# One tile of eight by products with the whole table, turns of four groups written out, experts on one bank with streamed weights

## The diff under test

Five tiles, one in each "turn" of four groups (eight tiles), are no longer gathered. TensorE multiplies the tile's 128 queries with all 16,384 down rows, in two halves of 64 x 128 rows (`d_x`), ScalarE takes the gelu of all, VectorE builds one-hot rows of the picked pairs, TensorE makes of them the weight of each table row for each query (`d_w`), VectorE multiplies it in (`d_weigh`), and TensorE multiplies with all up rows (`d_o`). Its picks are made in step D after those of the gathered tile beside it. At the start the down half of the table is turned on TensorE and stored in DRAM. Experts use one bank, the dense tile the other; expert weights are loaded again for each expert, two at a time. After the last turn the experts use both banks, with the weights of six experts kept in the room of the dense tile, and three steps run without a gather. The steps D, E, F, G of a turn have the order of each engine's work written out, without a loop.

```diff
+TURNS = GROUPS // 4
+HALF = EXP // 2
+CH = 4
+NCH = HALF // CH
+ROUND = 8
-EO = 4
+EO = 2
...
+            step(0, "R", None, None)
+            step(0, "N", (0, REST), None)
...
+            for R in range(1, TURNS - 1):
+                turn_steps(step, R, True)
+            turn_steps(step, TURNS - 1, False)
+            n = 4 * TURNS
+            step(TURNS, "1", (n, NB), (n - 1, n, NB))
+            step(TURNS, "2", (n + 1, NB), (n, n - 2, NB))
+            step(TURNS, "3", None, (n + 1, n + 1, NB))
...
-            gather(0, 1, N, True)
-            with pool.Fori(1, GROUPS + 1) as g:
-                gather(g * 2 - 1, 0, 128, False)
-                gather(g * 2, 1, 128, False)
+            gather(0, 0, 1, N, True)
+            gather(1, 1, 0, 128, False)
+            gather(2, 2, 1, 128, False)
+            for R in range(TURNS):
+                gather(R * 7 + 3, R * 8 + 3, 2, 128, False)
+                gather(R * 7 + 4, R * 8 + 4, 0, 128, False)
+                gather(R * 7 + 5, R * 8 + 6, 1, 128, False)
+                gather(R * 7 + 6, R * 8 + 7, 0, 128, False)
+                gather(R * 7 + 7, R * 8 + 8, 1, 128, False)
+                gather(R * 7 + 8, R * 8 + 9, 0, 128, False)
+                gather(R * 7 + 9, R * 8 + 10, 1, 128, False)
...
+            def expert_pe(g, nb, i, both):
...
+                to = X[i % 2] if both else X[0]
+                kept = both and e > 1
+                wa = wk[:, e - 2, 0:HID] if kept else w1_b[:, e % 2, :]
...
+                    pe.wait_ge(x_out, g * USES + i - (1 if both and 0 < i < USES - 1 and not (g == 4 * TURNS - 1 and i == 2) else 0))
...
+            def table_turns():
...
+                for c in range(2 * NCH):
+                    pe.wait_ge(rows_in[c % 8], c // 8 * 16 + 16)
+                    if c >= 2:
+                        pe.wait_ge(rows_out, c - 1)
+                    for q in range(CH):
+                        ins = pe.transpose(X[c % 2][:, q * EXP:q * EXP + EXP], gs[:, 4 * (c % 8) + q, :], ident[:])
+                    ins.then_inc(rows_ps, 1)
...
+            def d_x(R, half, lo, hi):
...
+                    pe.wait_ge(d_tab[c % 4], loads(R, half, c))
+                    for q in range(CH):
+                        ins = mm(X[1][:, q * 128:q * 128 + 128], tb[:, c % 4, q, :], qd[:], start=True, stop=True)
+                    ins.then_inc(d_used, 1)
+            def d_w(R, half, lo, hi):
...
+                    for p in range(ROUND // 2):
+                        ins = mm(o[:, 2 * p:2 * p + 2, :], hot1[:, r % 2, p, :], hot2[:, r % 2, p, :, :], start=True, stop=True)
+                    ins.then_inc(d_ps, 1)
+            def d_o(R, half, lo, hi):
...
+                        ins = mm(X[1][:, 0:D], gs[:, i, :], tb[:, c % 4, q, :], start=(i == 0), stop=(i == HALF - 1))
+                    ins.then_inc(d_used, 1)
...
+            def d_gelu(R, half, lo, hi):
...
+                    act.activation(gs[:, c * CH:c * CH + CH, :].rearrange("p a n -> p (a n)"), X[1][:, :], ACT.Gelu_apprx_tanh)\
+                        .then_inc(d_act, 1)
...
+                        act.dma_start(tb[:, c % 4, :, :].rearrange("p a d -> p (a d)"), turned[i * D:i * D + D, :]).then_inc(d_tab[c % 4], 16)
...
+                if not (isinstance(g, int) and g >= 4 * TURNS - 1):
+                    f = (e + 2) % E
+                    act.dma_start(w1_b[:, e % 2, :], w1[:, f * HID:f * HID + HID]).then_inc(w_in[e % 2], 16)
...
+            def d_spots(R, half, r):
...
+                tt(eq, iota[:, half * HALF:half * HALF + HALF].unsqueeze(1).to_broadcast(shape2),
+                   cols[:, 1, m].unsqueeze(2).to_broadcast(shape2), ALU.is_equal).then_inc(d_eq, 1)
+                tt(hot1[:, r % 2, :, :], iota.unsqueeze(1).to_broadcast(shape1),
+                   cols[:, 0, m].unsqueeze(2).to_broadcast(shape1), ALU.is_equal)
...
+            def d_weigh(R, half, r):
+                dve.wait_ge(d_ps, R * 33 + half * 16 + r + 2)
+                g = gs[:, :, r * ROUND:r * ROUND + ROUND]
+                tt(g, g, X[1][:, :].rearrange("p (i n) -> p i n", n=ROUND), ALU.mult).then_inc(d_dve, 1)
```

More of the change, by code:

```diff
@@ L162, in tower @@
         acc = sb("acc", [D, NB, N])
-        S = [bank("bank_s0"), bank("bank_s1")]
+        gs = sb("gs", [128, HALF, 128])
+        tb = sb("tb", [128, 4, CH, D])
+        hot1 = sb("hot1", [128, 2, ROUND // 2, EXP])
+        hot2 = sb("hot2", [128, 2, ROUND // 2, 2, HALF])
+        pick = sb("pick", [128, 3, HEADS * TOPK])
+        cols = sb("cols", [128, 2, 64])
+        own = sb("own", [128, 2, 64])
+        qd = sb("qd", [D, 128])
+        wk = gs[:].rearrange("p i n -> p (i n)")[:, 0:(E - 2) * 2 * HID].rearrange("p (e h) -> p e h", e=E - 2)
+        turned = nc.dram_tensor("turned", [2 * NCH * D, CH * EXP], F32, kind="Internal").ap()
+        A = [bank("bank_s0"), bank("bank_s1")]
         U = bank("bank_u")
@@ L215, in tower @@
         t_h2 = sem("t_h2")
-        unpacked = sem("unpacked")
+        unpacked = [sem(f"unpacked{j}") for j in range(2)]
+        unpacked_d = sem("unpacked_d")
+        rows_in = [sem(f"rows_in{c}") for c in range(8)]
+        rows_ps = sem("rows_ps")
+        rows_out = sem("rows_out")
+        rows_kept = [sem(f"rows_kept{c}") for c in range(8)]
+        d_pick = sem("d_pick")
+        d_tab = [sem(f"d_tab{c}") for c in range(4)]
+        d_used = sem("d_used")
+        d_ps = sem("d_ps")
+        d_act = sem("d_act")
+        d_eq = sem("d_eq")
+        d_hot = sem("d_hot")
+        d_dve = sem("d_dve")
+        w_in = [sem(f"w_in{e}") for e in range(2)]
+        w_kept = [sem(f"w_kept{e}") for e in range(2, E)]
         l_dve = sem("l_dve")
@@ L315, in end, with order @@
                 assert self.n == self.per, (self.s, self.n, self.per)
[L317 to L328, removed]
+        def order(R, k):
+            return {"R": 0, "N": 1}[k] if k in "RN" else R * 4 + 2 + "DEFG".index(k) if k in "DEFG" else 4 * TURNS + 1 + int(k)
@@ new lines, in units @@
+        def units(R, k):
+            if k == "R":
+                return {5 + u: (0, u, 1, N) for u in range(UNITS)}
+            if k == "D":
+                return {2 + 2 * u: (R * 7 + 3, u, 2, 128) for u in range(UNITS)}
+            if k in "NEFG":
+                t = 1 if k == "N" else R * 7 + 4 + 2 * "EFG".index(k)
+                here = {1 + u: (t, u, 0, 128) for u in range(UNITS)}
+                here.update({5 + u: (t + 1, u, 1, 128) for u in range(UNITS)})
+                return here
+            return {}
@@ new lines, in second, with following, chunk, loads @@
+        def second(R, k):
+            s = order(R, k)
+            return None if k not in "NDEFG" else (2 * s, 0 if k == "D" else 1, 1)
+        def following(R, k, more):
+            s = order(R, k)
+            if not more or k not in "RNDEFG":
+                return None
+            return (2 * s + 1, s + 1, 1, 2) if k in "NG" else (2 * s + 1, s + 1, 0, 0)
+        def chunk(R, half, c):
+            return R * (4 * NCH) + half * 2 * NCH + c
+        def loads(R, half, c):
+            return (R * NCH + (half * NCH // 2 + c // 4 + 1)) * 16
@@ L355, in pack, with unpack, up_rows, down_rows @@
                     sp.dma_start(h1p[p:p + n, j, :], h1[r:r + n, b, :]).then_inc(packed, 16)
-            def unpack(g, j, nb):
-                sp.wait_ge(t_h2, 2 * g + j)
+            def unpack(dst, src, j, done):
                 a = 128 - N
[L362 to L372, removed]
+                for b, r, n, p in ([(0, 0, N, 0), (1, 0, a, N)] if j == 0 else [(1, a, N - a, 0), (2, 0, N, N - a)]):
+                    sp.dma_start(dst[r:r + n, b, :], src[p:p + n, :]).then_inc(done, 16)
+            def up_rows(R, half, c):
+                i = half * HALF + c * CH
+                sp.dma_start(tb[:, c % 4, :, :], table.rearrange("(a b) w -> a b w", b=EXP)[:, i:i + CH, D:ROW]).then_inc(d_tab[c % 4], 16)
+            def down_rows(half, c):
+                i = half * NCH + c
+                sp.dma_start(tb[:, c % 4, :, :].rearrange("p a d -> p (a d)"), turned[i * D:i * D + D, :]).then_inc(d_tab[c % 4], 16)
+            def feed(R, half, lo, hi):
+                for c in range(lo, hi):
+                    sp.wait_ge(d_used, chunk(R, half, NCH + c) + 1)
+                    if c + 4 < NCH:
+                        up_rows(R, half, c + 4)
+                    elif not (half == 1 and isinstance(R, int) and R == TURNS - 1):
+                        down_rows(1 - half, c + 4 - NCH)
+            def store(m, g, nb):
+                sp.wait_ge(m_acc, m * E + E)
                 sp.sem_inc(carried)
@@ L387, in _ @@
                 sp.dma_start(dst, src).then_inc(loaded, 16)
+            for c in range(8):
+                table_rows(c)
             pack(0, REST)
[L389 to L397, removed]
@@ L415, in _, with step, load, pack_rows @@
-            run_steps(sp, step)
+            sp.wait_ge(setup_cb, 1)
+            for c in range(3):
```

(172 more changed lines are left out.)

2442 lines of the change are left out of this document (1998 added, 444 removed).

## The program it belongs to

```python
qh = (q_tok @ Wq.T + bq).reshape(-1, H, 2, HALF)
sub_scores = jnp.einsum('nhcf,hcef->nhce', qh, keys)           # 8 heads x 2 x 128 keys
s, idx = jax.lax.top_k(sub_scores, K)                          # 8 of 128, twice a head
all_scores = (s[:, :, 0, :, None] + s[:, :, 1, None, :]).reshape(-1, H, K * K)
all_idx = (idx[:, :, 0, :, None] * E + idx[:, :, 1, None, :]).reshape(-1, H, K * K)
best_s, best_pos = jax.lax.top_k(all_scores, K)                # 8 of 64 pairs
indices = jnp.take_along_axis(all_idx, best_pos, axis=-1)
x = jax.nn.gelu(jnp.einsum('nd,nhkd->nhk', q_tok, w_down_embed[indices]))
out = jnp.einsum('nhk,nhkd->nd', x * jax.nn.softmax(best_s, axis=-1), w_up_embed[indices])
...
h1 = gelu(einsum('bsd,edh->ebsh', x, w1) + b1);  eo = gelu(einsum('ebsh,eho->ebso', h1, w2) + b2)
return einsum('ebso,be->bso', eo, g)                            # g: two gates of eight per batch
```

## Where the time went without the edit

| what | value |
|---|---|
| median of 3 runs | 3658.17 us (3654.13 to 3659.03) |
| the profiled execution's own time | 3653.67 us |
| its span | 3651.9 us |
| mean granted clock of TensorE | 0.808 |
| busy: PE, DVE, ACT, POOL | 2653.3 (73%), 2136.9 (59%), 1984.1 (54%), 2628.6 us (72%) |
| chain that ended last | POOL 54%, issue 19%, PE 19%, ACT 4%, DVE 3%, DMA 1% |

### Its profile

The page is one execution under the profiler, slowest core; times in us unless marked ns, Lnnn a source line. Parts: engine busy times, 40 slices in busy tenths (PEclk is TensorE's granted clock), DMA queues, the critical chain, the costliest instruction groups (busy, mean ns, idle before and its releaser), DMA issues.

```text
span 3651.9 us, 49810 instructions
## 1 busy us (share of the span) xinstructions
PE 2653.3 (73%) x10589; PEld 1673.9 (46%) x10631; DVE 2136.9 (59%) x13273; ACT 1984.1 (54%) x5053; POOL 2628.6 (72%) x2772
## 2 busy tenths in 40 slices
PE   4455768777776877677787777768776777777588
PEld 2132545454454545445454444545444454544366
DVE  4345565565666555666656566666655666665543
ACT  1334465555556565555656555565655556565554
POOL 3777777777777777777777777777777777777740
PEclk7567788877888887888888878888888888888788
DMA  3233343343434344343434434343443433343420
GB/s 99 81 107 108 107 109 107 110 110 107 111 106 111 106 111 111 108 110 106 110 106 111 109 108 110 107 110 106 111 107 112 110 107 110 106 110 106 107 66 3
DMA packets 155456, 379.63 MB, mean 104 GB/s; under 512 B 50602, under 2 KB 66860, under 8 KB 154924
## 3 DMA queue, kind: packets, MB, share of 16 engines
q0 software_dynamic: 135168, 358.12, 36.2%
q1 hardware_dynamic: 20012, 19.10, 1.7%
HBM read 368.62 MB, written 2.79 MB: 102 GB/s over the span
## 4 chain that ended last, share of the span: by engine, by line
POOL 54%; issue 19%; PE 19%; ACT 4%; DVE 3%; DMA 1%; POOLq 0%; SPq 0%; DVEq 0%; ACTq 0%
POOL ring L456 54%; PE bank_u L533 4%; PE bank_x L679 3%; PE bank_x L675 2%; PE bank_s L524 2%; PE bank_l L617 2%; PE bank_l L609 2%; ACT ring L860 2%; PE bank_l L605 2%; DVE ring L1214 1%; DMA ring<-in_table_dram,idx 1%; PE bank_l L571 1%; ACT ht L921 1%; PE bank_l L584 1%; ACT vx L809 0%
## 5 line engine op out<-in xcount | busy, mean ns | idle before, releaser
L456 POOL DMA_INDIRECT ring<-in_table_dram,idx x2752 | 2626.2, 954 | 892.0 <-issue 887.1
L1214 DVE CUSTOM_DVE_ANT_0 ring<-ring,bank_q 128x128 f32<-128x128 f32 (+1 forms) x2752 | 587.2, 283 | 729.8 <-DMA ring<-in_table_dram,idx 665.0
L860 ACT ACTIVATE ring<-ring,vu 128x128 f32<-128x128 f32 (+1 forms) x2752 | 820.8, 388 | 85.0 <-DVE vu L1220 85.0
L533 PE MATMUL bank_u<-ring,ident 128*128 128x512 f32 (+1 forms) x1376 | 740.9, 688 | 104.5 <-ACT ring L860 104.5
L675 PE MATMUL bank_x<-z3t,w_s 128*128 128x255 f32 (+1 forms) x1408 | 437.3, 445 | 198.1 <-ACT ht L921 198.1
L921 ACT ACTIVATE ht<-bank_x,b_s 128x255 f32<-128x255 f32 (+1 forms) x704 | 289.9, 464 | 421.5 <-PE bank_x L675 419.9
L533 PEld LDWEIGHTS bank_u<-ring,ident 128*128 128x128 f32 (+1 forms) x1376 | 304.8, 227 | 444.6 <-issue 318.2
L675 PEld LDWEIGHTS bank_x<-z3t,w_s 128*128 128x128 f32 x1408 | 293.9, 221 | 303.7 <-ACT ht L921 221.4
L679 PE MATMUL bank_x<-ht,w_s 128*128 128x255 f32 (+1 forms) x1408 | 359.7, 401 | 21.9 <-ACT ht L921 21.9
L679 PEld LDWEIGHTS bank_x<-ht,w_s 128*128 128x128 f32 x1408 | 281.2, 206 | 78.2 <-ACT ht L921 37.8
L524 PE MATMUL bank_s<-ck,qt_s 128*128 128x512 f32 (+1 forms) x344 | 257.8, 842 | 21.8 <-ACT qt_s L809 13.3
(11 more groups left out here) (197 smaller groups left out, 3572.6 us busy)
## 6 DMA issues: line engine op xcount, KB each, us to landing
ring<-in_table_dram,idx POOLq DMA_INDIRECT x2752
w_s<-in_w_dram SPq DMA_DIRECT2D x2, 2048.0 KB
x_s<-in_xg_dram SPq DMA_DIRECT2D x21, 191.2 KB, 4.1
out_dram<-acc SPq DMA_DIRECT2D x21, 127.5 KB
h1p<-h SPq DMA_DIRECT2D x43, 42.5 KB
h<-h2p SPq DMA_DIRECT2D x43, 42.5 KB
ring<-in_pq_w_dram SPq DMA_DIRECT2D x1, 512.0 KB, 4.1
ring<-in_pkeys_dram SPq DMA_DIRECT2D x1, 512.0 KB, 4.0
```

The lines of the kernel that those rows point to most:

```text
L456: pool.indirect_dma_start(ring[0:rows, u, k, :], None, table, bass.IndirectOffsetOnAxis(ap=idx[0:rows, j, c:c + 1], axis=0)).then_inc(gath ...
L533: ins = mm(U[0:rows, :], ident[0:rows, 0:rows], ring[0:rows, u, 4 * c:4 * c + 4, D:ROW], start=(u == 0 and c == 0), stop=(u == UNITS - 1 a ...
L860: ins = act.activation(up, up, ACT.Copy, scale=vu[0:rows, u, k:k + 1])
L1214: ins = dve.tensor_tensor_reduce(w, w, qrep[r, j, :], 1.0, 0.0, ALU.mult, ALU.add, xu[r, k:k + 1])
```

## Timing with the edit

New time over old: 0.9656, so faster.

The kernel after takes 3527.28 us (median of 8 runs, 3520.98 to 3540.13), beside 3654.09 us for the kernel before on the same chip (3650.91 to 3659.59). The ratio is 0.9656, with a 95% interval of 0.9641 to 0.9671: faster by 127 us. The profiled execution has a span of 3532.8 us and a mean granted clock of 0.879 (0.808 before).

A forecast was written before the change was run, and what follows sets the result against it. GpSimd's gather issuing bounds the old kernel, TensorE just above GpSimd's floor the new turns: 3658 - 402 = 3256 us, plus 165 for the turns and 80 for start and end, gives 3501; predicted 3500 us, between 3370 and 3700.

The forecast's parts named there:

- 320 gathers fewer: On GpSimd: 5 of 43 tiles taken off, gathers of 1.255 us each, 402 us less, leaving 3256 us.
- A turn (four steps, seven gathered tiles) at 595 us: In the steady turns: 595 us each, 33 over GpSimd's floor, so 5 x 33 = 165 us come back.
- 570 us of work in a turn: On TensorE, per turn: 491 x 642/655, less 17 us of sums, plus 106 us of dense products.
- GpSimd's floor of 562: On GpSimd, per turn: issuing the gathers of seven tiles at 80.3 us each, down from 642 us for eight.
- 106 forecast: On TensorE, per dense tile: 384 products of 128x128, each two records of 0.1375 us, take 106 us.
- ScalarE has room, though table loads may come: On ScalarE: room is left, though 32 dense gelus a turn between experts' gelus can add table loads of 1.28 us each.
- The strongest way to the other side: In the turns: TensorE's waits don't overlap, a turn takes 650 us, the kernel 3776 us; chance of slower 0.20.
- 40 us at the start: At the start: table turned on TensorE before tile 1 is chosen, with only tile 0 (about 80 us) to gather; 40 us allowed.
- 40 us at the end: At the end: one group more runs with no gather beside it; 40 us more allowed.
- the 92 of the row that the forecast read: At the end: the old end took 92 us with GpSimd idle.

## Looking back

### Why the prediction was right in its time, and wrong in one of its reasons

The forecast was 3500 us, and the kernel takes 3527. The main cause of the gain is the one forecast: GpSimd's issuing set the pace of the kernel before (887 us of its idle time were issuing, 5 a wait for another engine), and 320 gathers fewer take 401.6 us off. 119 us of the span are left of that: the 35 tiles that the turns still gather take 187.7 us more than at the old pace (2999.3 us beside 2811.6), 83.0 us come back behind the last gather and 11.8 at the start.

*A turn (four steps, seven gathered tiles) at 595 us.* The size was right (600 on average), the reason wrong. The forecast took TensorE for the new bound: 570 us of work in a turn beside GpSimd's floor of 562, with waits on top. Its work came as priced (110.6 us of dense products, 106 forecast), but the granted clock, for which the forecast counted nothing, rose from 0.83 to 0.90 in the steady stretch, and TensorE was busy for 531 of 603 us. With three of four dense products left out the kernel took 3551 us, not less, and GpSimd's wait for picked indices, 151 us in all and the largest part of the 187.7, stayed at 144. So TensorE's work was not the bound of the whole turn; that step of the argument failed.

By the waits, what holds the turn is one of its four steps, step D, and the chain of work in it that goes through four engines, each of which works in the order written. Step D runs one gathered tile (80 us of gathers), where the others run two (160 us), but the whole chain from the layer norm to the next group's picks lies in it, and GpSimd can't go on without these picks. In the third turn, by VectorE's timeline, the joint norm waits for a copy that stands behind a transfer, the adding of the linear attention's output waits 16 us for TensorE, and the indices are out 101 us after the step's one tile began to be gathered (1512.3 to 1613.8 us), the last 20 us of them in VectorE's picking itself:

```profile
1539.36 0.68 DVE L2462 BATCH_NORM_STATS2 st<-h2d 85x6 f32<-85x128 f32 x3 [7.29 <-ACT h L1624]
...
1578.65 0.55 DVE L2504 TENSOR_TENSOR h<-bank_s,h 85x384 f32<-85x384 f32 x1 [16.21 <-PE bank_s L715]
...
1613.80 0.22 DVE L2581 SCALAR_TENSOR_TENSOR idx<-found 128x64 uint32<-128x64 f32 x1
```

In between TensorE is not idle but at other work. These are its rows between the gram (L691) and the output (L714) of that group, which wait in line behind experts, dense products and attention; the values (L701) are done at 1561, and ScalarE copies them at 1569.9:

```profile
1545.41 1.65 PE L691 MATMUL bank_s<-gv 85*128 85x128 f32 x6
...
1559.44 0.83 PE L701 MATMUL bank_s<-wv_s,mixed 128*128 128x128 f32 x6
...
1571.16 0.81 PE L708 MATMUL bank_s<-gv,wth_s 128*128 128x384 f32 x2
...
1576.34 0.38 PE L714 MATMUL bank_s<-mixed 128*85 128x128 f32 x2
```

That the order has a part in the wait is shown from two sides, with no work taken away. Moving two steps of that chain forward left 103 us of waits where 134 to 151 are seen with the order as it was, and the kernel took 3508 us. With the whole chain put first the wait ahead of that tile, 117 us in five turns, was gone altogether. But then the kernel took 3597 us: the ring's units came free too late (118 us of waits), and the picks behind were late by 20 us a turn. So that order only moved the time, and one that gives both sides theirs was not found here.

Load is not ruled out beside the order. From the start of step D's gathers to the end of the wait TensorE is busy for 366 of 421 us (four turns together) and ScalarE for 354. With the dense gelu from the experts' table and three of four dense products left out, 117 us of waits stayed and the kernel took 3514 us, a time that the intervals don't separate from the 3508 of the two steps moved. But that run freed ScalarE there (276 us) more than TensorE (338 us), whose clock fell. So a TensorE that is nearly full in this one step stays open as a cause, and so does how much of the 151 us can be had. Whether the experts' single bank costs time inside the turns was not tried.

*ScalarE has room, though table loads may come.* They came: 653 loads, beside 315 before. And it had room: with 212 us less of ScalarE's work and nothing else changed the kernel took 3523 us, the same. Not at will, though: with the dense products cut to a quarter as well, the same relief brought 3551 us down to 3514.

*The strongest way to the other side,* waits on TensorE that bring a turn to 650 us, did not come about: TensorE stood idle for 72 of 603 us, and the clock rose.

*40 us at the start,* for the turning of the table on TensorE, was too much: 11.8 us were lost. The turning lies within the gathers of the first tile, which took as long as before; ahead of the second one GpSimd waited 11.5 us for TensorE to sum the first tile's rows.

*40 us at the end,* for one group more that runs without a gather beside it, was half of it. 83 us came (the old stretch behind the last gather was 130 us long, not the 92 of the row that the forecast read): three steps run there without a gather, and TensorE is busy for 174 of 214 us in them. The part of the change that was made for this, two banks and kept weights, is worth 99 us: with one bank and weights loaded again the kernel took 3626 us. The forecast did not price it.

*The slower gathers,* 36 us, the forecast did not see.

The terms missed by +23 (the turns), -28 (the start) and +43 (the end), 38 together, and the time by 27; the rest lies in the spread of the runs (the kernel before took 3654 us here, 3658 in the forecast, and the profiled execution of the kernel after, from which the terms are read, 3535). The near hit is in part luck: errors that cancel.

### What to carry to other kernels

Where one engine's issuing paces a kernel and the others are 55 to 75% busy, work moved off it pays at its full price per piece, but only until the longest chain of a step no longer fits under the pieces that are left: count the pieces that each step still has against its own chain, and read the busy times of that step, not of the whole turn. Where a wait stays although an engine was given less work, see first whether that engine was freed in the step in question. The order of the chain can be changed without taking work away, in small moves, as whatever stood before it has a deadline too. And price the end: steps that lose their cover there run at their own speed, and a second bank and weights that are already in place, tried together, were worth 99 us.

### What the runs showed of the hardware

Leaving matmuls out gave back much less than they took. With three of four dense products left out, their three groups fell in the third turn from 110.6 to 45.3 us busy, but TensorE's busy time in that stretch only from 531 to 500: its mean granted clock there fell from 0.90 to 0.86, between the levels of 1.2 and 2.4 GHz, and the experts' matmuls went from 425 to 462 ns. These are the experts' matmuls and the dense groups in that run:

```profile
L906 PE MATMUL bank_x<-z3t,w_b 128*128 128x255 f32 x256 | 84.9, 462 | 21.2 <-ACT ht L1784 10.9 <-ACT eo L1789 8.4 <-DMA w_b<-in_w_dram 1.8
L964 PE MATMUL bank_x<-hot 128*128 128x128 f32 x64 | 16.3, 342 | 14.0 <-DVE gs L2649 14.0
L950 PE MATMUL bank_x<-qd,tb 128*128 128x128 f32 x64 | 15.5, 327 | 3.1 <-ACT gs L1714 3.0
L976 PE MATMUL bank_x<-tb,gs 128*128 128x128 f32 x64 | 13.5, 322 | 7.3 <-DMA tb<-in_table_dram 7.1
```

Some gathers took longer beside one kind of VectorE operation. In the five turns 117 of 2240 took over 1.05 us (about 0.95 is usual), 44 us more in all (before, 26 of 2560, 8 us), and 88 of these 117 overlap the multiply that makes the second one-hot rows, which reads both operands from SBUF; of the 2123 others, 115 do. The one-hot compare and the weighing are as long, but read one operand from PSUM; 31 and 36 of the 117 overlap them. That is a coincidence in time, and no run here took the multiply away.

```profile
L2642 DVE TENSOR_TENSOR hot<-found,own 128x512 f32<-128x512 f32 x160 | 108.8, 680 | 0.0
L2649 DVE TENSOR_TENSOR gs<-gs,bank_x 128x512 f32<-128x512 f32 x160 | 108.7, 679 | 52.1 <-PE bank_x L964 51.9
L2639 DVE TENSOR_TENSOR hot<-bank_q,cols 128x512 f32<-128x512 f32 x160 | 108.5, 678 | 0.0
```

The Trainium skill, in "SBUF — State Buffer", section "Who interferes with whom", says that a VectorE instruction with two SBUF inputs contends with a GpSimd instruction that reads SBUF. The trace agrees as far as a coincidence goes: the one of the three that has two SBUF inputs is the one that most long gathers overlap.
